# The last pair of the second feed-forward stage, worked tile by tile with its rounding on VectorE

**Profiler page.** How to read it: one execution, slowest core, us unless ns; L and a number is a source line. 1 busy time by engine, 2 the same in 40 slices (tenths; PEclk the granted TensorE clock), 3 DMA queues, 4 the chain that set the end, 5 groups by cost and what they waited for, 6 DMA issues and landing times.

```text
span 642.1 us, 14029 instructions
## 1 busy us (share of the span) xinstructions
PE 577.3 (90%) x5407; PEld 425.6 (66%) x5407; DVE 483.7 (75%) x1009; ACT 352.6 (55%) x661; POOL 306.5 (48%) x353
## 2 busy tenths in 40 slices
PE   3989998799999999879999788999989988699996
PEld 3878887466666689847766665655556655477775
DVE  6868887566666646889998667777787875899972
ACT  5642222344444451369997744454544446699973
POOL 6531111222322224466887566444555335577763
PEclk9989999999999999989999988999999999799999
DMA  9500000000000000000000000000000000001011
GB/s 245 134 2 1 3 1 3 1 1 1 2 1 3 1 23 13 2 0 2 2 1 1 2 1 1 2 1 2 2 2 1 2 2 2 1 17 34 17 34 33
DMA packets 15909, 9.56 MB, mean 15 GB/s; under 512 B 1447, under 2 KB 15719, under 8 KB 15845
## 3 DMA queue, kind: packets, MB, share of 16 engines
q1 hardware_dynamic: 15844, 8.68, 5.2%
HBM read 6.59 MB, written 2.10 MB: 14 GB/s over the span
## 4 chain that ended last, share of the span: by engine, by line
PE 43%; DVE 22%; POOL 12%; issue 11%; ACT 10%; DMA 1%; POOLq 0%; SPq 0%; DVEq 0%; ACTq 0%
PE ps L1263 6%; PE ps L1413 4%; PE ps L1430 4%; PE ps L1279 4%; PE ps L1435 3%; PE ps L1454 3%; PE ps L1524 3%; DVE r L889 3%; DVE m L929 3%; POOL G L327 3%; PE ps L1270 3%; POOL arena L420 2%; ACT S L541 2%; ACT qbd L567 2%; PE ps L1543 2%
## 5 line engine op out<-in xcount | busy, mean ns | idle before, releaser
L385 POOL TENSOR_TENSOR A<-S,r 126x512 f32<-126x512 f32 x36 | 37.7, 1048 | 143.6 <-DVE r L892 131.4
L420 POOL TENSOR_SCALAR_AFFINE_SELECT arena<-arena 128x1024 f32<-128x1024 f32 x32 | 35.9, 1121 | 71.4 <-ACT arena L722 71.3
L327 POOL TENSOR_TENSOR G<-S,hoff 128x704 f32<-128x704 f32 x32 | 48.7, 1521 | 33.4 <-DVE S L1025 31.3
L1430 PE MATMUL ps<-wguT,xnt 128*128 128x352 f32 x128 | 52.5, 493 | 12.7 <-ACT xnt L631 11.4
L722 ACT ACTIVATE arena<-ps 128x1024 f32<-128x1024 f32 x32 | 32.7, 1023 | 47.7 <-PE ps L1524 47.7
L1454 PEld LDWEIGHTS ps<-wdT,xnt 128*128 128x128 f32 (+1 forms) x384 | 51.3, 196 | 8.6 <-ACT xnt L638 2.6
L1454 PE MATMUL ps<-wdT,xnt 128*128 128x128 f32 (+1 forms) x384 | 54.9, 280 | 1.9 <-ACT xnt L638 1.9
L1110 DVE TENSOR_TENSOR arena<-ps,XN 128x1024 f32<-128x1024 f32 x32 | 39.2, 1224 | 17.9 <-PE ps L1524 17.9
L889 DVE TENSOR_REDUCE r<-S 126x16 f32<-126x512 f32 x36 | 24.7, 685 | 32.5 <-ACT S L541 32.5
L1435 PE MATMUL ps<-wguT,xnt 128*128 128x352 f32 x128 | 45.2, 477 | 0.0
L545 ACT ACTIVATE arena<-ps 128x456 f32<-128x456 f32 x36 | 19.9, 552 | 39.6 <-PE ps L1279 39.6
(11 more groups left out here) (201 smaller groups left out, 1513.1 us busy)
## 6 DMA issues: line engine op xcount, KB each, us to landing
X<-in_x SPq DMA_DIRECT2D x8, 256.0 KB, 5.4
out<-X SPq DMA_DIRECT2D x8, 256.0 KB, 2.3
arena<-in_wqkvT SPq DMA_DIRECT2D x4, 256.0 KB, 5.4
band<-in_band SPq DMA_DIRECT2D x1, 897.8 KB
arena<-in_wqkvT SPq DMA_DIRECT2D x1, 512.0 KB, 8.4
early<-in_wfc SPq DMA_DIRECT2D x1, 512.0 KB, 9.9
kI<-in_scaled_eye SPq DMA_DIRECT2D x1, 192.0 KB
XN<-in_wattn SPq DMA_DIRECT2D x1, 192.0 KB, 2.2
```

Source lines behind the costliest of these rows:

```text
L327: tt(out=hgrid, in0=hmoved[k], in1=hoff[k][:, :], op=ALU.subtract).then_inc(s["fh_grid"], 1)
L385: tt(out=A1v[:, w % NW, :].rearrange("p (h m) -> p h m", m=M), in0=S1v[:, w % NW, :].rearrange("p (h m) -> p h m", m=M), in1=r1[:, 3, w % ...
L420: nc.gpsimd.affine_select(out=masked[n % 2][:, 8:16, :], in_=raw.rearrange("p (h t) -> p h t", t=P), pattern=[[0, 8], [1, P]], compare_op= ...
L1430: mm(ps[:, GATE_BANK, 0:F], xT[t // QD % 2][:, t % QD, :], wguT[:, 0:F], start=True, stop=True).then_inc(s["f_gate"], 1)
```

**Timings so far.**

| What | Value |
|---|---|
| median of 3 runs | 646.8 us |
| the profiled execution's own time | 643.94 us |
| its span in the trace | 642.1 us |
| PE / DVE / ACT / POOL busy over the span | 90% / 75% / 55% / 48% |
| PE / DVE / ACT / POOL busy, 632.00 to 637.00 us | 3.19 / 0.20 / 1.95 / 2.90 us |
| PE / DVE / ACT / POOL busy, 637.00 to 642.10 us | 1.94 / 0.00 / 0.38 / 0.00 us |
| granted TensorE clock from 622 to 642.1 us | 1.00 |

**Computes.**

```python
def fp4_quant_dequant(x):            # blocks of 16 along the last dimension
    xb = x.reshape(shape[:-1] + (shape[-1] // BLOCK, BLOCK))
    scale = jnp.max(jnp.abs(xb), axis=-1, keepdims=True) / 6.0
    scale = jnp.maximum(scale, jnp.float32(1e-12))
    xn = xb / scale
    idx = jnp.searchsorted(_MID, jnp.abs(xn))
    q = _GRID[idx] * jnp.sign(xn) * scale
    return q.reshape(shape)
...
gate = fp4_linear(x, w_gate)         # 128 -> 352; both operands quantised
y = fp4_linear(x, w_up)              # 128 -> 352
h = jax.nn.silu(gate) * y
return fp4_linear(h, w_down)         # 352 -> 128
```

**Patch.** For the last pair of the second feed-forward stage alone, every step is done for one tile of 352 values at a time instead of both. Its subtraction and its multiplication by the scale run on VectorE, and POOL is no longer given that pair. Its transposes and its down products have PSUM banks of their own (0 and 7; 1 and 2). On ScalarE the copies of the two pairs before it stand at other places in the order, and on TensorE both transposes of the last pair stand ahead of the down products of pair 14. The last four tiles are stored as two, one and one instead of at once. The load of bfc signals `consts_loaded` in place of a semaphore of its own.

```diff
--- before.py
+++ after.py
@@ -55,6 +55,7 @@
 RND = 4194304.0
 RND_MIN = RND * (1.0 + 2.0 ** -7)
 GATE_BANK, X_BANK, T_BANK, OUT_BANK = 0, 7, 5, 5
+LAST_T, LAST_OUT = (0, 7), (1, 2)
 W3_BANKS = ((0, 1, 2), (3, 0, 1))
 FRONT_A, FRONT_B, SCORE_BANK, STATE_BANK, NUM_BANK = 7, 0, 1, 5, 6
 ATT_FILL = {13: -4, 19: -3, 25: -2, 31: -1}
@@ -284,7 +285,7 @@
             sp.dma_start(wfc[:, :, :], wfc_d.rearrange("(c p) n -> p c n", p=P)).then_inc(s["a_loaded"], 16)
             for t, d in ((kI, scaled_eye_d), (valid, valid_d), (headones, headones_d), (rowhead, rowhead_d)):
                 sp.dma_start(t[tuple(slice(None) for _ in t.shape)], d).then_inc(s["consts_loaded"], 16)
-            sp.dma_start(bfc[:, :], bfc_d.rearrange("(a n) -> a n", a=1).to_broadcast([P, P])).then_inc(s["bfc_loaded"], 16)
+            sp.dma_start(bfc[:, :], bfc_d.rearrange("(a n) -> a n", a=1).to_broadcast([P, P])).then_inc(s["consts_loaded"], 16)
             sp.wait_ge(s["av_done"], U)
             for t, d in ((tri, tri_d), (blockmask, blockmask_d)):
                 sp.dma_start(t, d).then_inc(s["b_loaded"], 16)
@@ -296,10 +297,16 @@
             sp.dma_start(bproj[:, :], bproj_d.rearrange("(a n) -> a n", a=1).to_broadcast([P, P])).then_inc(s["b_loaded"], 16)
             ov = out_d.rearrange("b (t p) c -> p (b t) c", p=P)
 
-            for k in range(QN):
-                sp.wait_ge(s["f_x_done"], ffn_pairs(1, 2 * k + 2))
-                sp.dma_start(ov[:, QD * k:QD * (k + 1), :], X[:, QD * k:QD * (k + 1), :]).then_inc(s["stored"], 16)
-            sp.wait_ge(s["stored"], 16 * QN)
+            def store(lo, hi, done):
+                sp.wait_ge(s["f_x_done"], ffn_pairs(1, done))
+                sp.dma_start(ov[:, lo:hi, :], X[:, lo:hi, :]).then_inc(s["stored"], 16)
+
+            for k in range(QN - 1):
+                store(QD * k, QD * (k + 1), 2 * k + 2)
+            store(TILES - 4, TILES - 2, PN - 1)
+            store(TILES - 2, TILES - 1, PN)
+            store(TILES - 1, TILES, PN + 1)
+            sp.wait_ge(s["stored"], 16 * (QN + 2))
 
 
         @block.gpsimd
@@ -334,7 +341,7 @@
                     q = (r + FILL) // 2
                     if r % 2 and q < QN:
                         quantise_x(q)
-                    if 0 <= r - 1 < PN:
+                    if 0 <= r - 1 < PN - p:
                         quantise_h(r - 1)
 
                 def finish(r):
@@ -391,7 +398,7 @@
                    in1=bfc[:, :].unsqueeze(1).broadcast_to([P, QD, P]), op=ALU.add).then_inc(s["bfc_added"], 1)
 
             g.wait_ge(s["wT_done"], 1)
-            g.wait_ge(s["bfc_loaded"], 16)
+            g.wait_ge(s["consts_loaded"], 16 * 5)
             for w in range(B * WN):
                 att1_scale(w)
                 if w >= LEAD and w % NW == 0:
@@ -659,8 +666,47 @@
                     a.wait_ge(s["fh_offset"], 2 * n + 1)
                     act(hoff[r % 2][:, :], hoff[r % 2][:, :], ACT.Identity, bias=lnc[:, 3:4]).then_inc(s["fh_offset"], 1)
 
+                def last_square(k):
+                    a.wait_ge(s["fh_ratio"], ffn_pairs(p, PN) + k)
+                    act(hoff[1][:, k * F:(k + 1) * F], up_banks(PN - 1)[:, k, :], ACT.Square, scale=SQ).then_inc(s["fh_offset"], 1)
+
+                def last_offset(k):
+                    a.wait_ge(s["fh_offset"], 2 * ffn_pairs(p, PN - 1) + 2 * k + 1)
+                    act(hoff[1][:, k * F:(k + 1) * F], hoff[1][:, k * F:(k + 1) * F], ACT.Identity,
+                        bias=lnc[:, 3:4]).then_inc(s["fh_offset"], 1)
+
+                def last_turn_copy(k):
+                    n = ffn_pairs(p, PN - 1)
+                    need(a, "f_down", n - 1)
+                    a.wait_ge(s["fh_T"], 2 * n + k + 1)
+                    act(hT[1][:, k, :, :], ps[:, LAST_T[k], 0:3 * P].rearrange("p (c n) -> p c n", c=3), ACT.Copy).then_inc(s["fh_T_copied"], 1)
+
+                def last_copy(k):
+                    a.wait_ge(s["f_down"], ffn_pairs(p, PN) + k)
+                    act(X[:, TILES - 2 + k, :], ps[:, LAST_OUT[k], 0:P], ACT.Copy).then_inc(s["f_x_done"], 1)
+
+                def last_step(r):
+                    if r == PN - 1:
+                        last_square(0)
+                        down_copy(r - 3)
+                        last_offset(0)
+                        hT_copy(r - 2)
+                        last_square(1)
+                        last_offset(1)
+                        down_copy(r - 2)
+                    if r == PN:
+                        hT_copy(r - 2)
+                        for k in range(2):
+                            last_turn_copy(k)
+                        down_copy(r - 2)
+                        for k in range(2):
+                            last_copy(k)
+
                 def step(r):
                     q = (r + FILL) // 2
+                    if p == 1 and r >= PN - 1:
+                        last_step(r)
+                        return
                     if 0 <= r + 1 < PN:
                         silu(2 * r + 2)
                     if 0 <= r - 2 < PN:
@@ -677,7 +723,7 @@
                         offset_h(r)
                     if p == 0 and r == PN + 1:
                         lin_spread(0)
-                    if 0 <= r - 2 < PN:
+                    if 0 <= r - 2 < PN and (p == 0 or r < PN - 2):
                         down_copy(r - 2)
                 return step, normalise
             (step0, normalise0), (step1, normalise1) = ffn(0), ffn(1)
@@ -866,7 +912,7 @@
             copy(out=small[:, 2:3], in_=ps[:, 2, 2 * P:2 * P + 1]).then_inc(s["norm_copied"], 1)
             v.wait_ge(s["norm_copied"], 1)
             ts(out=zT[:, :, :], in0=a_bd, scalar1=small[:, 2:3], scalar2=None, op0=ALU.mult).then_inc(s["z0_done"], 1)
-            v.wait_ge(s["consts_loaded"], 16 * 4)
+            v.wait_ge(s["consts_loaded"], 16 * 5)
 
 
             def att1_heads(t):
@@ -1024,9 +1070,70 @@
                     need(v, "fh_grid", n - 1)
                     tt(out=pair(hmoved[r % 2]), in0=up_banks(r), in1=pair(hoff[r % 2][:, :]), op=ALU.add).then_inc(s["fh_moved"], 1)
 
+                last = up_banks(PN - 1)
+                last_blocks = last.rearrange("p k (b j) -> p k b j", j=BLK)
+                last_largest = up_banks(PN - 1, F, F // BLK)
+
+                def last_of(t, k):
+                    return t[:, k * F:(k + 1) * F]
+
+                def last_blk(c, k):
+                    return hblk[1][:, c, k * F // BLK:(k + 1) * F // BLK]
+
+                def last_gated(k):
+                    v.wait_ge(s["f_silu"], ffn_tiles(p, TILES - 1 + k))
+                    v.wait_ge(s["f_up"], ffn_tiles(p, TILES - 1 + k))
+                    tt(out=last[:, k, :], in0=last[:, k, :], in1=sil[2 + k], op=ALU.mult).then_inc(s["f_h"], 1)
+                    v.wait_ge(s["f_h"], ffn_pairs(p, PN) + k)
+                    reduce(out=last_largest[:, k, :], in_=last_blocks[:, k, :, :], axis=AX, op=ALU.max,
+                           apply_absolute_value=True).then_inc(s["fh_absmax"], 1)
+
+                def last_ratio(k):
+                    n = ffn_pairs(p, PN) + k
+                    v.wait_ge(s["fh_absmax"], n)
+                    need(v, "fh_quant", ffn_pairs(p, PN - 2))
+                    ts(out=last_blk(2, k), in0=last_largest[:, k, :], scalar1=1.0 / 6.0, scalar2=1e-12, op0=ALU.mult,
+                       op1=ALU.max).then_inc(s["fh_scale"], 1)
+                    v.wait_ge(s["fh_scale"], n)
+                    recip(out=last_blk(1, k), in_=last_blk(2, k)).then_inc(s["fh_inverse"], 1)
+                    v.wait_ge(s["fh_inverse"], n)
+                    stt(out=last_blocks[:, k, :, :], in0=last_blocks[:, k, :, :], scalar=TIE,
+                        in1=last_blk(1, k).unsqueeze(2).broadcast_to([P, F // BLK, BLK]), op0=ALU.mult,
+                        op1=ALU.mult).then_inc(s["fh_ratio"], 1)
+
+                def last_move(k):
+                    v.wait_ge(s["fh_offset"], 2 * ffn_pairs(p, PN - 1) + 2 * k + 2)
+                    need(v, "fh_grid", ffn_pairs(p, PN - 2))
+                    tt(out=last_of(hmoved[1], k), in0=last[:, k, :], in1=last_of(hoff[1], k), op=ALU.add).then_inc(s["fh_moved"], 1)
+
+                def last_quantise(k):
+                    v.wait_ge(s["fh_moved"], ffn_pairs(p, PN) + 2 * k)
+                    tt(out=last_of(hmoved[1], k), in0=last_of(hmoved[1], k), in1=last_of(hoff[1], k),
+                       op=ALU.subtract).then_inc(s["fh_moved"], 1)
+                    v.wait_ge(s["fh_moved"], ffn_pairs(p, PN) + 2 * k + 1)
+                    need(v, "fh_T", 2 * ffn_pairs(p, PN - 2))
+                    tt(out=hquant[1][:, k, :].rearrange("p (b j) -> p b j", j=BLK), in0=last_of(hmoved[1], k).rearrange("p (b j) -> p b j", j=BLK),
+                       in1=last_blk(2, k).unsqueeze(2).broadcast_to([P, F // BLK, BLK]), op=ALU.mult).then_inc(s["last_quant"], 1)
+
+                def last_step(r):
+                    if r == PN - 1:
+                        last_gated(0)
```

(34 more changed lines are left out.)

**Predicted.** The last pair's latency, not any engine's load, sets the end: 2.0 us less in the gap, 0.3 and 0.6 given back, 0.1 regained, about 1.2; with 0.6 for the store, 1.8 us less, 645.0 us, range 643.9 to 646.4.

**Outcome.** Change in run time: -0.38%.

Over 20 runs of each the changed kernel took 645.24 us (641.83 to 647.87) and the kernel before 647.44 us (643.48 to 651.9). The ratio is 0.9962, with a 95% interval of 0.9944 to 0.9981, which is 2.46 us less (1.2 to 3.6); the two medians differ by 2.20 us. The profiled execution took 646.51 us with a span of 644.8 us: longer than the 642.1 us of before, although the kernel is faster, because single executions differ by several microseconds ahead of the part that was changed. So the traces are compared from a common point: the start of VectorE's ratio of pair 14, the last operation that both kernels still do for a whole pair in the same place of the order. It lies at 623.63 us before and at 628.32 us after. How late a single execution reached that point differs; the medians less the tail behind it, 647.44 - 18.47 and 645.24 - 16.48, agree within 0.3 us.

A forecast was written before the change was run, and what follows sets the result against it.

The forecast's parts named there:

- The gap from the last move to its transposes: Last pair's second tile: two VectorE operations of 0.51 us replace POOL's 1.52 and 1.39; about 3.1 to 1.1 us, 2.0 less.
- The second tile's move: On VectorE, last pair: split operations and queueing behind pair 14's move end it near 632.5, 0.3 us later than the pair's.
- The first tile was to be gated: Last pair's first tile: can be gated as soon as VectorE ends the ratio of pair 14, at 624.53 us.
- TensorE was to cost 0.6 us: After the last transposes TensorE runs pair 14's down products back to back with pair 15's, costing about 0.6 us.
- the smaller last copy: The last copy into X, being smaller, gives 0.1 us back.
- The last store: At the kernel's end it moves one tile instead of four; 0.6 us off the 2.3 us landing, an estimate.
- The rival: ScalarE holds pair 13's down copy behind the second tile's offsets, delaying TensorE; 3 us more gives 648 us; slower: chance 0.05.

**Why the prediction was right, and where its steps missed.**

The forecast was 1.8 us less, 645.0 us; measured were 645.24 us, and 2.46 us less than 20 runs of the kernel before (ratio 0.9962, 0.9944 to 0.9981). From the start of VectorE's ratio of pair 14, which is the same work in both kernels, the trace ends after 16.48 us where it ended after 18.47: 1.99 us, inside that interval. The main cause is the shorter way from the last move (VectorE's adding of the rounding offset) to its transposes: VectorE rounds and scales one tile of 352 values where POOL did it for the pair of 704, and the way fell from 3.12 to 1.17 us. Less 0.30 us by which that move came later, and 0.41 us more from the start of the transposes to the last copy's end, this leaves 1.24 us ahead of the last copy into X (14.48 for 15.72 us); the smaller last store brought the other 0.75 us.

That 645.0 lies so near 645.24 is in part luck: the forecast started from 646.8 us, the median of three runs, which over 20 runs became 647.44, and the gain was larger than forecast, which made up for most of the difference.

The terms of the sum, one by one:

- The gap from the last move to its transposes was to fall from about 3.1 to 1.1 us, with two VectorE operations of 0.51 us for POOL's 1.52 and 1.39. It fell from 3.12 to 1.17; the operations took 0.53 and 0.52. This term was right.
- The second tile's move was to end 0.3 us later than the pair's. It ended 8.87 us after the start of that ratio, the common point, for 8.57. The number was right and the reason only in part. The reason given was split operations and the move of pair 14, and ScalarE's offset for the second tile was indeed ready 0.31 us later than the pair's had been (7.95 for 7.64). But what held the second tile's move for the last 0.40 us was VectorE's rounding of the first tile, which the sum left out: its subtraction took 1.13 us, while the second tile's took 0.53. That the move of half the values takes 0.52 us instead of 0.89 made up for it.
- The first tile was to be gated (multiplied by its SiLU) as soon as VectorE ended the ratio of pair 14. It waited another 0.32 us for that tile's up product on TensorE.
- TensorE was to cost 0.6 us by running pair 14's down products behind the last transposes, and the smaller last copy to save 0.1. From the start of the last transposes to the last copy's end it took 4.44 us instead of 4.03, a net 0.41 where 0.5 was forecast; the copy took 0.28 us instead of 0.38. With those down products put between the last two tiles' transposes the last copy ended 0.59 us earlier, so the mechanism was right.
- The last store was to gain 0.6 us. It gained 0.75 (2.00 us behind the last copy instead of 2.75), and with the four tiles stored at once again it was 2.75. This term was a little too small; it was a guess, since the trace of before has stores of one size only.
- The rival, pair 13's down copy held behind ScalarE's offsets, which would have turned the gain into a loss at a wait longer by 3 us, was real and small: that copy ended at 8.22 us after the common point instead of 7.91, and the last transposes waited for VectorE anyway. The copy of pair 12, which the change moves as well, ended at 4.41 us instead of 3.90.

One thing was read too simply: that taking POOL's two operations off the path brings their time, whatever stands around them. The parts of the change need each other. With VectorE in POOL's place for the whole pair, and tiles, banks, order and stores as before, the pair was scaled 1.2 us earlier but the last copy into X ended only 0.48 us earlier (15.24 us), because TensorE was still in pair 14's down products and the second tile's transposes then waited for the copy that frees their shared bank. With tiles, banks and order as in the change but POOL on the last pair, the last copy ended at 17.15 us, 2.67 later than with VectorE and 1.43 later than before the change. Of the 2.67, 1.04 us came because POOL's four operations take 3.38 us in a row and can start only when it is done with pair 14, 1.64 us after the first tile was moved. The other 1.63 came because TensorE's granted clock then fell to 0.53, about 1.2 of its 2.4 GHz, for some 3.5 us, in both executions that were traced. The clock fell after TensorE had waited 0.58 and 1.12 us; with POOL kept and the second of these waits filled with pair 14's down products it stayed at 1.00, so POOL by itself does not bring the half clock. The Trainium skill, "TensorE: Matmul & The Clock Gate", Part 1, says that the clock gate follows how busy TensorE has lately been; these two traces agree, though no run varied the waits alone.

How much VectorE is worth thus depends on the order around it: 2.67 us in the order of the change (14.48 against 17.15), but 0.29 us once pair 14's down products fill TensorE's wait (13.89 against 14.18, one trace of each), in which order POOL, too, keeps the clock whole. What limits the tail of the changed kernel from the last transposes on is TensorE, which then has two pairs of down products left; the faster engine matters as far as it keeps TensorE from waiting.

Some things stay open. The whole time sets POOL by tiles (a ratio of 1.0024 to the kernel before, 0.9996 to 1.0052) apart from the changed kernel (0.9962, 0.9944 to 0.9981), but not POOL with the products between (0.9973, 0.9944 to 1.0002), so the order of those rests on the traces. Of the tail 1.99 us are shown, and 2.46 were measured; the rest lies within the interval and no run looked for it. The own banks and the split into tiles were not tried apart from each other. Nor was the semaphore of the bfc load tried alone, which acts far ahead of the tail; the kernel with VectorE for the whole pair had it too and took 1.0003 of the time before.

**What to carry to other kernels.**

At a pipeline's end, count what TensorE, or whichever engine works last, still has to do, and put its ready work into its waits, ahead of the transposes that must wait; here this reorder alone moved the last copy by 0.59 us, twice what the choice between VectorE and POOL was then worth. Taking a slow operation off the path brings its full time only if the next engine is free and its bank is free (0.48 of 1.2 us came through where they were not); look at both in the trace. A last store is cheaper when it is small: here it took 0.75 us less for a quarter of the bytes. And where single executions differ by more than the change is worth, compare traces from a common operation: here the spans said 2.7 us slower, the tails 2.0 us faster.

**What the runs showed of the hardware.**

A VectorE subtraction with both operands in SBUF, 128x352 float32, took 0.53 us with POOL idle and 1.13 us when it started while POOL was in a scaling from SBUF; it ended 0.37 us after POOL did (636.19 against 635.82). The kernel with pair 14's down products between the last two tiles and the one with the last four tiles stored at once had it at 1.12 us in the same place. VectorE's operations with one operand in PSUM beside a busy POOL kept their 0.52 us. The Trainium skill, "SBUF — State Buffer", "SBUF: two separate sides", says that a VectorE operation with two SBUF inputs and a POOL operation reading SBUF exclude each other on a shared port pair, the later one waiting; the trace agrees that the later one was held, though 0.37 us behind POOL's end is less than the 0.53 us that it takes alone. No run varied this by itself.

With POOL on the last pair tile by tile, TensorE's waits near the end were 0.66, 0.69, 0.18, 0.58 and 1.12 us, and half the clock followed for about 3.5 us, which cost 1.63 us. The changed kernel, with waits of 0.65, 0.69, 0.18 and 0.89 us, and the kernel before, with waits of 0.41 to 0.69 us, kept the clock whole. The changed kernel's stretches around its last wait (us, busy of PE, PEld, DVE, ACT and POOL with counts, granted clock, DMA share, GB/s):

```profile
636.00:640.00 4.00, 2.93 (x25) 2.43 (x25) 2.20 (x5) 2.37 (x6) 0.00 (x0) 1.00 0.22 66
640.00:644.80 4.80, 2.48 (x23) 2.29 (x21) 0.00 (x0) 0.94 (x3) 0.00 (x0) 1.00 0.19 55
```

A store of 256 KB landed 2.3 us after its issue, one of 128 KB after 1.8, one of 64 KB after 1.5: in the changed kernel's trace seven stores of 256 KB (their median), one of 128 KB and two of 64 KB.
